# A decoder layer: biases carried by the weights' last column, and the first normalisation moved to GpSimd in halves

### Which function is being tuned?

```python
x = x + attn(layernorm(x), W_qkv, b_qkv, W_o, b_o)

def attn(x, W_qkv, b_qkv, W_o, b_o):
    normed = x * rsqrt(mean(x * x, axis=-1, keepdims=True) + EPS)
    qkv = normed @ W_qkv.T + b_qkv
    qkv = qkv.reshape(*qkv.shape[:-1], 16, 64, 3)
    q, k, v = (qkv[..., 0], qkv[..., 1], qkv[..., 2])
    scores = einsum('bqhd,bkhd->bhqk', q, k)
    ...  # causal mask, softmax over axis -2
    return z @ W_o.T + b_o
```

### What does the change do?

n gets a one in its last feature alone, in place of its own last value. Because a normalised row sums to zero, that value is minus the sum of the others, so the last column of the weights is subtracted from each of the other columns, and the last column then holds the bias (with the sign that each side needs). Row sums, `b_over_d` and the added one are gone. GpSimd normalises x in two halves of four tiles, then subtracts for the value weights, and fills k_st and v_pad behind that. TensorE turns the first half of n between the first two pairs of G, and the second half ahead of the third slot. x is loaded in two halves; ScalarE issues the load of the bias and two of the four weight loads.

```diff
         @block.sync
-            sp.dma_start(resid[:, :, :], x.rearrange(tiles, p=P)).then_inc(s_x, 16)
...
-            for i in range(4):
...
+            for i in range(2):
+                sp.dma_start(resid[:, 4 * i:4 * i + 4, :], x.rearrange(tiles, p=P)[:, 4 * i:4 * i + 4, :]
+                             ).then_inc(s_x[i], 16)
+            for i in (0, 2):
+                load_qkv(sp, i)
...
         @block.gpsimd
-            pool.wait_ge(s_mv, NT)
-            step(pool.tensor_scalar(tmp8[:, 0, :], mv[:, 0, :, 1], EPS_LN, EPS_RMS, ALU.add, ALU.mult))
-            step(pool.tensor_tensor(tmp8[:, 0, :], tmp8[:, 0, :], mv[:, 0, :, 1], ALU.add))
-            step(pool.tensor_scalar(negm[:, 0, :], mv[:, 0, :, 0], -1.0, None, ALU.mult))
-            pool.tensor_tensor(rstd[:, 0, :], tmp8[:, 0, :], half[:, :], ALU.pow).then_inc(s_rstd, 1)
+            step(pool.memset(norm[:, :, LAST:D], 1.0))
+            for i in range(2):
+                ts = slice(4 * i, 4 * i + 4)
+                pool.wait_ge(s_mv, 4 * i + 4)
+                step(pool.tensor_scalar(tmp8[:, 0, ts], mv[:, 0, ts, 1], EPS_LN, EPS_RMS, ALU.add, ALU.mult))
+                step(pool.tensor_tensor(tmp8[:, 0, ts], tmp8[:, 0, ts], mv[:, 0, ts, 1], ALU.add))
+                step(pool.tensor_tensor(rstd[:, 0, ts], tmp8[:, 0, ts], half[:, 0:4], ALU.pow))
+                for t in range(4 * i, 4 * i + 4):
+                    pool.tensor_scalar(norm[:, t, 0:LAST], resid[:, t, 0:LAST], mv[:, 0, t, 0:1], rstd[:, 0, t:t + 1],
+                                       ALU.subtract, ALU.mult).then_inc(s_n1, 1)
+            for i in range(4):
+                pool.wait_ge(s_w[i], 16)
+                hs = slice(2 * i, 2 * i + 2)
+                last = pool.tensor_tensor(wv_c[:, hs, 0:LAST], w_nat[:, hs, 2, 0:LAST],
+                                          w_nat[:, hs, 2, LAST:D].to_broadcast([P, 2, LAST]), ALU.subtract)
+            last.then_inc(s_v_prep, 1)
 
             pool.memset(k_st[:, :, :].bitcast(F32), TWO_ONES).then_inc(s_const, 1)
             pool.memset(v_pad[:, :, :], 1.0).then_inc(s_const, 1)
...
         @block.tensor
+            def n_turn(i):
+                if i == 1:
+                    pe.wait_ge(s_set_lo, 2)
+                for t in range(4 * i, 4 * i + 4):
+                    pe.wait_ge(s_n1, t + 1)
+                    last = pe.transpose(ps[:, 6, P * (t % 4):P * (t % 4) + P], norm[:, t, :], ident[:, :])
+                last.then_inc(s_set, 1)
+
             g_pairs(0)
+            n_turn(0)
             g_pairs(1)
-            for t in range(NT):
...
             g_pairs(2)
             g_pairs(3)
...
-            for slot in slots:
+            for at, slot in enumerate(slots):
+                if at == 2:
+                    n_turn(1)
...
         @block.scalar
-            q_sums(0)
-            q_sums(1)
+            for i in (1, 3):
+                load_qkv(act, i)
             q_weights(0)
             q_weights(1)
-            q_sums(2)
-            q_sums(3)
             g_out(0, 0)
-            g_out(1, 1)
-            act.wait_ge(s_const, 3)
-            n_out(0)
+            n_out(0, 1)
             q_weights(2)
-            n_out(1)
+            g_out(1, 2)
             q_weights(3)
-            g_out(2, 4)
-            g_out(3, 5)
+            g_out(2, 3)
+            g_out(3, 4)
...
         @block.vector
+            def k_weights(i):
                 dve.wait_ge(s_w[i], 16)
                 hs = slice(2 * i, 2 * i + 2)
-                row_addition(1, hs)
...
                 for hp in range(2):
                     r = slice(64 * hp, 64 * hp + 64)
-                    dve.tensor_tensor(wk_blk[r, hs, D * hp:D * hp + D], w_nat[r, hs, 1, :],
-                                      row_add[r, 1, hs].unsqueeze(2).to_broadcast([64, 2, D]), ALU.add
-                                      ).then_inc(s_wprep, 1)
-                if i == 1:
-                    first_norm()
...
+                    dve.tensor_tensor(wk_blk[r, hs, D * hp:D * hp + LAST],
+                                      w_nat[r, hs, 1, LAST:D].to_broadcast([64, 2, LAST]), w_nat[r, hs, 1, 0:LAST],
+                                      ALU.subtract).then_inc(s_wprep, 1)
...
-            n_low(0)
+            k_weights(0)
+            k_weights(1)
+            k_weights(2)
             g_low(0, 1)
-            g_low(1, 2)
+            n_low(0, 2)
+            k_weights(3)
+            g_low(1, 3)
             t_low(0, 0)
             t_low(0, 1)
-            g_low(2, 5)
-            g_low(3, 6)
-            n_low(1)
+            g_low(2, 4)
+            g_low(3, 5)
+            n_low(1, 6)
```

More of the change, by code:

```diff
@@ L43 @@
 MAX_ROW = DH * len(PARTS_Q)
+LAST = D - 1
 TWO_ONES = 1.0 + 0x3F80 / 2.0 ** 23
@@ L103, in decoder_layer @@
         zT = p01[:, H * S + H * P:].rearrange("p (c q) -> p c q", c=HP)
+        wq_c = p01[:, 0:1024].rearrange("p (hh d) -> p hh d", d=D)
         wo_nat = p01[:, 6144:7168]
@@ L108, in decoder_layer @@
         b_nat = sb("b_nat", [P, HP, 3])
-        row_add = sb("row_add", [P, 3, HP])
-        b_over_d = sb("b_over_d", [P, HP, 3])
         woT = sb("woT", [P, HP, D])
@@ L151, in decoder_layer @@
         half = sb("half", [P, NT])
-        one = sb("one", [P, 1])
         score = sb("score", [P, NT, NE])
@@ L163, in decoder_layer @@
         ps = ctx.enter_context(nc.psum_tensor("ps", [P, 8, 512], F32))
-        s_x, s_bias, s_wo, s_ctx, s_wx, s_ffnb = (sem(n) for n in ("s_x", "s_bias", "s_wo", "s_ctx", "s_wx", "s_ffnb"))
+        s_bias, s_wo, s_ctx, s_wx, s_ffnb = (sem(n) for n in ("s_bias", "s_wo", "s_ctx", "s_wx", "s_ffnb"))
+        s_x = [sem(f"s_x{i}") for i in range(2)]
         s_w = [sem(f"s_wqkv{i}") for i in range(4)]
@@ L171, in decoder_layer @@
         s_dve = sem("s_dve")
[L172 to L175, removed]
+        s_bn, s_mv, s_n1 = sem("s_bn"), sem("s_mv"), sem("s_n1")
+        s_bias_in, s_wprep, s_q_prep, s_v_prep = sem("s_bias_in"), sem("s_wprep"), sem("s_q_prep"), sem("s_v_prep")
         s_set, s_set_ev, s_set_lo = sem("s_set"), sem("s_set_ev"), sem("s_set_lo")
@@ L283, in decoder_layer @@
         ring_bank = {k: 3 + i % 3 for i, k in enumerate(ring)}
-        G_BANK, H_BANK, Y_BANK = (0, 1, 2, 5), (0, 1, 2, 5), (6, 3)
+        G_BANK, H_BANK, Y_BANK = (0, 1, 2, 7), (0, 1, 2, 5), (6, 3)
         flat = [k for slot in slots for k in slot]
@@ L327, in split_m, with load_qkv @@
             split(eng, step, [m_part[:, i, :] for i in range(3)], m_f[:, :], m_r[:, :], s_mpart, 3 * b)
+        def load_qkv(eng, i):
+            eng.dma_start(w_in[:, 768 * i:768 * (i + 1)].rearrange("p (hh n) -> p hh n", hh=2),
+                          w_qkv.rearrange("(hh p c) d -> p hh (c d)", p=P, c=3)[:, 2 * i:2 * i + 2, :]
+                          ).then_inc(s_w[i], 16)
         @block.sync
         def _(sp):
-            sp.dma_start(resid[:, :, :], x.rearrange(tiles, p=P)).then_inc(s_x, 16)
-            w_view = w_qkv.rearrange("(hh p c) d -> p hh (c d)", p=P, c=3)
-            sp.dma_start(b_nat[:, :, :], b_qkv.rearrange("(hh p c) -> p hh c", p=P, c=3)).then_inc(s_bias, 16)
-            for i in range(4):
-                sp.dma_start(w_in[:, 768 * i:768 * (i + 1)].rearrange("p (hh n) -> p hh n", hh=2),
-                             w_view[:, 2 * i:2 * i + 2, :]).then_inc(s_w[i], 16)
+            for i in range(2):
[3 more added lines that the diff above has]
+                load_qkv(sp, i)
             sp.dma_start(wo_nat, w_o).then_inc(s_wo, 16)
@@ L414, in _ @@
                                pattern=[[0, 4], [1, P]], channel_multiplier=-1).then_inc(s_const, 1)
-            pool.memset(one[:, :], 1.0)
             pool.memset(wk_mem[:, :], 0.0).then_inc(s_const, 1)
@@ L497, in g_pairs @@
                 for hh in (2 * i, 2 * i + 1):
-                    last = pe.matmul(ps[:, G_BANK[i], 256 * (hh % 2):256 * (hh % 2) + 256], w_nat[:, hh, 0, :],
+                    last = pe.matmul(ps[:, G_BANK[i], 256 * (hh % 2):256 * (hh % 2) + 256], wq_c[:, hh, :],
                                      wk_blk[:, hh, :], start=True, stop=True)
                 last.then_inc(s_set, 1)
+            def n_turn(i):
[5 more added lines that the diff above has]
+                last.then_inc(s_set, 1)
             g_pairs(0)
+            n_turn(0)
             g_pairs(1)
-            for t in range(NT):
[L506 to L509, removed]
             g_pairs(2)
@@ L534, in t_of @@
             def t_of(b, u):
-                if b == 0 and u < 3:
-                    pe.wait_ge(s_set_lo, (2, 2, 5)[u])
+                if b == 0:
+                    pe.wait_ge(s_set_lo, 2 + u // 2)
                 bank = ring_free(("T", b, u))
@@ L548, in prepare @@
                 if n == 2:
-                    pe.wait_ge(s_wprep, 9)
+                    pe.wait_ge(s_v_prep, 1)
+                    pe.wait_ge(s_bias_in, 4)
                 if n >= 2:
@@ L815, in _ @@
         def _(act):
```

(54 more changed lines are left out.)

### What does the profiler show before the change?

One profiled execution on the slowest core, in us unless ns is written; L12 is line 12 of the kernel. 1 busy time (PEld: TensorE's weight loads), 2 busy tenths in 40 slices (PEclk: granted clock), 3 DMA queues, 4 the chain that ended last, 5 costly groups with the idle time before them and its releaser, 6 DMA issues.

```text
span 345.2 us, 5907 instructions
## 1 busy us (share of the span) xinstructions
PE 311.9 (90%) x2177; PEld 233.1 (68%) x2194; DVE 205.2 (59%) x470; ACT 166.1 (48%) x482; POOL 56.2 (16%) x88
## 2 busy tenths in 40 slices
PE   6468999999998989797978888889999999999995
PEld 2356767787786667455634433458889998899895
DVE  3979766555639684974487886245455444433432
ACT  2435976747845664366445677844122112211310
POOL 5730047031003200740110201120020000000000
PEclk9859999999999999999989998999999999999999
DMA  7800002551100010001003680000000000100001
GB/s 220 202 1 1 2 2 38 65 63 18 41 6 3 4 46 0 0 5 47 2 5 66 237 235 3 2 0 2 0 2 1 3 0 2 30 2 0 2 0 30
DMA packets 13868, 11.98 MB, mean 35 GB/s; under 512 B 2600, under 2 KB 10896, under 8 KB 13840
## 3 DMA queue, kind: packets, MB, share of 16 engines
q1 hardware_dynamic: 13840, 11.61, 14.3%
HBM read 7.84 MB, written 0.52 MB: 24 GB/s over the span
## 4 chain that ended last, share of the span: by engine, by line
PE 74%; DVE 18%; issue 3%; ACT 3%; DMA 1%; another core or an unknown queue 0%; DVEq 0%; ACTq 0%
PE ps L775 17%; PE ps L514 7%; PE ps L515 7%; PE ps L516 7%; PE ps L587 6%; PE ps L620 4%; PE ps L632 4%; DVE mneg L1127 4%; PE ps L665 4%; PE ps L701 4%; PE ps L686 2%; PE ps L594 2%; PE ps L622 2%; DVE negmax L1096 2%; DVE norm L1010 2%
## 5 line engine op out<-in xcount | busy, mean ns | idle before, releaser
L891 ACT ACTIVATE p<-ps,negmax 128x256 f32<-128x256 f32 (+1 forms) x128 | 52.8, 431 | 25.5 <-DVE negmax L1096 25.2
L775 PEld LDWEIGHTS ps<-w_raw,hid 128*128 128x128 f32 x512 | 59.5, 192 | 1.4
L775 PE MATMUL ps<-w_raw,hid 128*128 128x128 f32 x512 | 59.6, 275 | 0.0
L943 ACT ACTIVATE hid<-ps,b1T 128x512 f32<-128x512 f32 x32 | 21.9, 688 | 73.8 <-PE ps L516 73.8
L1127 DVE TENSOR_REDUCE mneg<-ps 128x2 f32<-128x512 f32 x64 | 42.3, 684 | 14.3 <-PE ps L665 13.5
L920 ACT ACTIVATE px<-ps 128x512 f32<-128x512 f32 x64 | 35.4, 602 | 18.9 <-PE ps L686 15.9
L1219 DVE SCALAR_TENSOR_TENSOR resid<-ps,wgt,resid 128x128 f32<-128x128 f32 x64 | 18.0, 345 | 42.8 <-PE ps L775 42.8
L1096 DVE TENSOR_REDUCE negmax<-ps 128x2 f32<-128x512 f32 (+1 forms) x48 | 32.9, 686 | 17.3 <-PE ps L589 11.0
L665 PE MATMUL ps<-k_st,q_mem 128*128 128x256 bf16 x128 | 24.9, 278 | 8.9 <-DVE mneg L1127 8.1
L1200 DVE TENSOR_SCALAR hid<-ps,b1T 128x512 f32<-128x512 f32 x32 | 23.8, 749 | 10.9 <-PE ps L516 10.8
L877 ACT CAST t_hi<-ps 128x512 fp32r<-128x512 f32 x32 | 18.7, 594 | 20.9 <-PE ps L516 20.4
(11 more groups left out here) (175 smaller groups left out, 555.8 us busy)
## 6 DMA issues: line engine op xcount, KB each, us to landing
w_raw<-in_L_ffn_W SPq DMA_DIRECT2D x1, 2048.0 KB, 9.3
w_in<-in_L_attn_W_qkv SPq DMA_DIRECT2D x4, 384.0 KB, 5.2
k_st<-k_part SPq DMA_DIRECT2D x12, 128.0 KB
q_mem<-q_part SPq DMA_DIRECT2D x48, 32.0 KB
resid<-in_x SPq DMA_DIRECT2D x1, 512.0 KB, 4.6
p<-in_L_attn_W_o SPq DMA_DIRECT2D x1, 512.0 KB, 6.6
p<-in_ctx SPq DMA_DIRECT2D x1, 512.0 KB, 7.8
out_dram<-resid SPq DMA_DIRECT2D x2, 256.0 KB, 2.3
```

The source lines that it names most:

```text
L775: last = pe.matmul(ps[:, Y_BANK[k % 2], P * tt:P * tt + P], hid[:, k % 2, c, P * tt:P * tt + P], w2_sb[:, NC * e + c, :], start=(c == 0), ...
L891: last = act.activation(dst, bank[:, n * i:n * i + n], ACT.Exp, bias=negmax[:, kt, h:h + 1], accum_out=psums[:, kt, h:h + 1])
```

### How fast was the old version?

| | |
|---|---|
| median of 3 runs | 346.68 us (345.67 to 348.85) |
| span of the profiled execution | 345.2 us |
| TensorE matmul busy | 311.9 us (90%) |
| VectorE busy | 205.2 us (59%) |
| ScalarE busy | 166.1 us (48%) |
| GpSimd busy | 56.2 us (16%) |
| share of the chain that ended last | PE 74%, DVE 18%, issue 3%, ACT 3% |
| VectorE busy, 10 to 25 us, by stretches of 5 us | 4.93, 4.83, 3.86 us |
| TensorE busy, the same | 1.69, 3.74, 3.24 us |
| granted TensorE clock, the same | 1.00, 0.52, 0.50 |
| the first T matmul (L514) starts | 23.62 us |

### What happened to the run time?

New time over old: 0.9707, so faster.

The changed kernel takes 336.8 us (median of 4 runs, 336.25 to 337.23) against 346.85 us of the kernel before (median of 4 runs as well), a ratio of 0.9707 (95% interval 0.9676 to 0.9738): 10.05 us less. The profiled execution has a span of 334.5 us, 10.7 less than before.

The account below looks back on a forecast made before the run. The prediction took VectorE to set the start and TensorE to be nearly always busy from 24 us. Terms 10.5, +0.7, +0.3 and -1.5 us were summed to about 9.8 us off: 337.0 us, 8 in 10 between 333.5 and 342.0.

Parts of the forecast that it names:

- the start's gain reaches the end: Whole kernel: TensorE is nearly always busy from about 24 us, so the start's gain should reach the end almost whole.
- VectorE's eight normalisations and the row sum at 18.72 us set the start: Set-up on VectorE: normalisations took 5.76 us, a tiny row sum sat 2.35 us; GpSimd's two memsets delayed the first normalisation.
- the set-up matmuls would be done at 13.7 us: End of set-up on TensorE: four matmuls at full clock, 1.1 us instead of 2.04, end near 13.7 us, 10.5 us earlier.
- four normalisations at 0.45 us: First half of x on GpSimd: four normalisations at 0.45 us each, after the power near 7.3 us, end near 9.1 us.
- the full clock would give 0.7 us: First products on TensorE, after the set-up: they run at full clock too, a gain of 0.7 us.
- the low part of g and the second half's transposes would take back 1.5: Between first products and scores: four transposes move in and the low part of g competes, a loss of 1.5 us.
- taking the value weights off VectorE would give 0.3 us: Value weights: their preparation leaves VectorE, a gain of 0.3 us.
- The sum: Whole kernel: all terms together take about 9.8 us off, giving 337 us.
- a gapless run of GpSimd work: GpSimd, about 10.8 to 20.2 us: holds VectorE's last weight preparation, kernel 345 us; a few microseconds' delay at most expected.

### Why was the prediction right?

The main cause of the gain: VectorE was shut out by GpSimd twice in the set-up, on the path that TensorE waited for. The first normalisation waited for GpSimd's fills of k_st and v_pad (the eight took 5.76 us where they need 2.14), and a two-column step of a row sum waited for GpSimd's addition to x (2.34 us where it needs 0.16). In the kernel before with nothing added but a wait that holds the fills back until the normalisation is done, both stalls were gone and the time fell from 346.87 to 340.43 us, 6.4 of the 10.05 us. In the changed kernel with the fills put ahead again it rose from 336.8 to 341.81 us; there it was mostly GpSimd's own normalisations that came late (4.5 us), because GpSimd was busy with the fills.

The Trainium skill, "SBUF — State Buffer", section "Who interferes with whom", says that a VectorE instruction in a mode that uses both port pairs, which `tensor_scalar` can enter, is blocked while a GpSimd instruction that started first holds the shared pair, and that one with two SBUF inputs contends with a GpSimd instruction that reads SBUF, not with one that only writes it. The traces agree in three places: the normalisation (`tensor_scalar`) waited for the fills, 4.16 us for one; a weight preparation with two SBUF inputs ran beside a fill in its usual 0.42 us; a row sum's step with two SBUF inputs took 2.34 instead of 0.16 us beside GpSimd's addition, which reads. In a fourth the meeting was milder: beside GpSimd's normalisation, which reads too, a weight preparation took 0.56 instead of 0.42 us and was not held to the end of it.

Point by point:

- That the start's gain reaches the end, since TensorE is nearly always busy from 24 us on: right. The splitting of the keys into parts on GpSimd began at 38.3 instead of 48.18 us (9.9 earlier), the last products of the first attention 9.8 us earlier (124.6 against 134.4), the end of the span 10.7.
- That VectorE's eight normalisations and the row sum at 18.72 us set the start, and that the fills held the first of them: right, shown by the 340.43 us with the fills held back.
- That the set-up matmuls would be done at 13.7 us, 10.5 earlier: they were done at 15.30, 8.9 earlier, a miss of 1.6 us. Two things failed. The first is the term "four normalisations at 0.45 us": written as subtract and multiply with the mean as it stands, one takes 0.93 us on GpSimd in the mean, so the first four took 3.9 instead of 1.8 us and ended at 11.4, not 9.1 us (from there on the forecast was 0.7 us too long). With 128 instead of 127 columns one took 0.90 us; with the mean negated beforehand and added, 0.46 us at its shortest and 0.62 in the median. The second is a path that the forecast left out: the weights land at 8.2 us, and VectorE prepares them and makes a low part of g before it reaches n. With the shorter normalisation the first four took 2.4 us and ended at 10.07, but the low part of n ended at 12.55, not 11.3 us, and the set-up matmuls only at 14.67. So the price of the normalisation accounts for 0.6 of the 1.6 us, and the path through the weights and VectorE bounds the rest.
- That between the first products and the scores the full clock would give 0.7 us, and that the low part of g and the second half's transposes would take back 1.5: the first about right, the second wrong in sign. From the end of the set-up matmuls to the first transposes of W_o it took 4.63 us instead of 5.61. The clock gave about 0.6 of this: the second low part of t started 9.48 us earlier, after set-up matmuls that ended 8.88 earlier. The four transposes (16.57 to 17.17 us) fell into a time in which TensorE would have waited for the parts of t. In the kernel before, the products of the third pair of heads waited 0.86 us for a low part of g that they do not read; in the changed kernel they wait for the second low part of g only and run at 18.27 us without a stop. What remains is a wait of 0.71 us for the low part of the second half of n ahead of the transposes of W_o; the kernel before had the same wait, hidden behind those products. Before and after:

```profile
28.82 0.39 PE L514 MATMUL ps<-n_parts,g_hi 128*128 128x256 f32 x1 [0.86 <-DVE g_lo L1044]
```

```profile
19.93 0.66 PE L582 MATMUL ps<-ident,p 128*128 128x128 f32 x4 [0.71 <-DVE n_parts L1041]
```

- That taking the value weights off VectorE would give 0.3 us: not seen. The lead was 9.86 us just before the place where VectorE used to prepare them, and 9.8 to 9.9 behind it.
- The sum owes its closeness to luck as well. Its terms add up to 10.0 us, where it says about 9.8. The gain of the set-up was put 1.6 us too high; behind it the terms gave back 0.5 us where 1.0 was won up to the transposes of W_o, 1.5 too low. The two misses nearly cancel, and 336.8 us came out against a forecast of 337.0.
- That a gapless run of GpSimd work might hold VectorE's last weight preparation and undo the gain: this did not come. Its two instructions, beside a normalisation on GpSimd, took 1.00 us instead of 0.86.
- The rest of the gain: with the normalisation alone moved to GpSimd, in one pass and with the row sums kept, the kernel took 338.44 us, 1.6 above the changed one. Taking x in halves is worth having: with both halves made to wait for all statistics the changed kernel took 339.58 us, 2.8 more. That is no better than the 338.44 us of the kernel that keeps the row sums, whose GpSimd normalisation is the short one that adds; so no gain of taking the row sums away shows by itself.

The profiled executions differ by 0.8 us more than the 9.86 us that are won by the first transposes of W_o. Between about 155 and 228 us the lead grows from 9.7 to 10.9 us, and in 170 to 180 us the kernel before was granted 0.83 of TensorE's clock, the changed one 1.00 in the stretch ten microseconds earlier that answers to it. What made that difference was not tried.

### What carries over to other kernels?

Before moving work off an engine, look for a single instruction whose time is many times that of its neighbours of the same shape (here 4164 ns, where the median of the eight was 339), and see what the other engine ran at that moment: putting long GpSimd fills behind VectorE's critical instructions cost one wait here and gave 6.4 of the 10.05 us. When work goes to GpSimd, take its price from the same operation with the same operands, not only from the same shape. And once the longest set-up chain is cut, the next is close behind: making the first four normalisations 1.5 us shorter moved the first product by 0.6 us only.

### What did the runs show of the hardware that was not expected?

- Whether a waiting VectorE instruction gets in between two GpSimd instructions that follow each other closely is not settled by these runs. In the kernel before, the first normalisation (started at 10.98 us, ended at 15.14) waited through both fills, the first of which ended at 13.85 and the second at 15.06 us. With the fills first, two small instructions on the biases waited for one fill each: one ended at 8.70 us behind the first fill (8.67), the next at 9.94 behind the second (9.91).
- On GpSimd a 128-partition normalisation of 127 columns took 0.81 us at its shortest as subtract and multiply with the mean in place, and 0.46 us as add and multiply with a negated copy of it. Of the two differences, operation and operand, the runs don't say which.
- VectorE's preparations of the key weights (two SBUF inputs) and GpSimd's normalisation lengthen each other where they meet. In the changed kernel a preparation took up to 0.56 us instead of 0.42 and a normalisation up to 1.08 instead of 0.81; in the add form it took up to 0.70 instead of 0.46. The loads are not the reason: in 14 to 15 us the DMA engines were as busy as before (share 1.06), no preparation ran beyond 14.04 us, and the normalisation there took 0.82 us.
- A short delay of the start is dearer than itself: 2.04 us of later normalisations became 3.1 us at the first product, since TensorE, left waiting, then ran its next eight matmuls partly at 1.2 GHz (0.70 of the clock granted in 15 to 20 us; 3.46 instead of 2.16 us).
